# Row units ahead of the routing, the feed-forward input turned into a combine bank, narrower masks, two-tensor clip and scale

## The chip, the cores and the metric

The kernel runs on one NeuronCore of a Trainium2 chip. The metric is the device time of one execution in microseconds (us). Five engines run side by side, each with a queue of its own that it works off in order: TensorE (matrix products into PSUM), VectorE, ScalarE and GpSimd (element-wise work), and SyncE, which here only issues transfers. They wait for one another through semaphores.

## The reference

The input is `x` with 8 batches of 256 rows and 128 columns, and a context of the same shape. Four layers follow one another, each with a residual:

```python
x = x + L0_xattn(layernorm(x), ctx, ctx)      # 16 heads of 8, window: a query sees the keys of its own
                                              # and the previous block of 64 with c >= r and c <= r + 64
x = x + L0_ffn(layernorm(x))                  # 8-bit quantized input, ternary weights 128 -> 512, depthwise
                                              # convolution over 3 rows, silu, quantized again, 512 -> 128
x = x + L1_xattn(layernorm(x), ctx, ctx)      # 16 heads of 64, linear scores (no softmax)
x = x + L1_ffn(layernorm(x))                  # 16 experts, sigmoid gate, 2 of 4 groups, top 4, plus a shared one

def act_quant(x):
    scale = 127.0 / jnp.clip(jnp.max(jnp.abs(x), axis=-1, keepdims=True), 1e-05)
    return jnp.clip(jnp.round(x * scale), -128, 127) / scale
```

## The kernel before

The kernel is written by hand, engine by engine: one function per engine lists its instructions in their order, and `have(engine, name, batch, count)` is a wait on a semaphore. There is no scheduler; the written order is the order on the chip. The batches are pipelined: iteration `t` works on attention 0 of batch `t` (stage 1), on the feed-forward, attention 1 and the experts of batch `t - 1` (stage 2), and prepares batch `t + 1`. A set-up works out products of weights and batch 0's first half; iterations 1 to 6 are full ones (2 to 5 or 6 in a hardware loop), 7 and 8 lack parts. The profile has their instructions by line, the lines of the text below.

Of one full iteration, in the order of TensorE:

- `mix` (L1023) forms the attention-1 matrix from eight products; `key_pair` (L901, L906) writes a mask and the scores of 64 keys, for two halves of the heads, into the banks A0 and A1. ScalarE's `exps` (L598) reads them; `values` (L925) multiplies.
- Between these stand the steps of the feed-forward of batch `t - 1`: `ffn_up` (L962), `ffn_take`, `ffn_conv` and `ffn_silu` on VectorE (L1476, L1483, L1487, L1494), `ffn_turn` (L971), `ffn_quant2` on VectorE (maximum L1500, clip L1503, reciprocal, inverse L1506, scale L1510), `ffn_scale` (L978), `ffn_round2` (L1516, L1522), `ffn_down` (L987), `add2` (L1531).
- `turn3`, `attend` and `route` (L1035, L1043, L1049) turn and multiply the normalized rows for attention 1 and the gate; `logits` (L1055) follows. `VectorE.route` is a chain of some twenty small dependent steps that ends with the combine weights (L1621), which `turn_weights` (L1074) turns.
- `experts` on TensorE: nine blocks of gate and up products (`gate_up`, L1066 and L1067), `combine` (L1086), nine down products (`down`, L1098). Among them stand the eight `row_unit`s of batch `t + 1`: a mask (L876) and sixteen small products (L882), whose row maxima VectorE takes (`row_max`, L1414), and at the end `max_rows` (L890). A row unit needs all rows of Q and K of its batch: they are split in three parts (ScalarE, GpSimd L487 and L491), written to memory and read back by transfers that SyncE issues (L290, L279).
- GpSimd's `weigh` (L510) multiplies the products by the combine weights. VectorE's `norm_apply` (L1389) normalizes with the statistics of which GpSimd makes the inverse root (`norm`, L473 and L476). `finish` (L1635) adds the residual into `y`.

The input of the feed-forward is quantized on VectorE (`ffn_max`, `ffn_quant`, L1449 to L1468), turned by TensorE (`ffn_in`, L945, L949) into bank F0 and read by ScalarE (L604, L607, L610).

## Time and profile before

| | us |
|---|---|
| median of three runs (412.13 to 414.20) | 414.19 |
| profiled execution | 414.31 |
| its span, first to last instruction | 412.5 |
| TensorE busy (86% of the span) | 355.0 |
| VectorE busy (74%) | 304.3 |
| ScalarE busy (47%) | 194.2 |
| GpSimd busy (28%) | 116.8 |

The span runs from the first to the last instruction; around it lie 1.8 us. Times of matmuls include their tail, so a busy TensorE is not one at its peak. In the timeline, a row is a group of like instructions: where it starts, how long it lasts, and in brackets how long the engine was idle before it and who ended that.

### The profile page before, as it was taken

Reading aid. Unit: us, or ns where it says so; the run is one execution under the profiler, and the core shown is the slowest. Engines: PE = TensorE matmul, PEld = TensorE weight load, DVE = VectorE, ACT = ScalarE, POOL = GpSimd, SP = SyncE. Lnnn points to the kernel's source line nnn. Section 1 sums busy time; section 2 is a strip of 40 time slices with the busy share of each in tenths; the row PEclk is TensorE's granted clock in tenths of the full one; section 3 lists DMA queues with packets and bytes.
Section 4 is the critical chain, followed back from the end, with each engine's and each line's share of the span. In section 5 each row is a group of like instructions: output and inputs, shape, how many; then the busy total and the mean of one; then the engine's idle time right before and its main releaser. Section 6 shows DMA issues by size and latency. Waiting matters only on the chain.

```text
span 412.5 us, 14320 instructions
## 1 busy us (share of the span) xinstructions
PE 355.0 (86%) x5508; PEld 268.2 (65%) x5508; DVE 304.3 (74%) x1031; ACT 194.2 (47%) x400; POOL 116.8 (28%) x185
## 2 busy tenths in 40 slices
PE   2959988999998899999998999899999988749586
PEld 1826655776766677767776676667676766537466
DVE  6726859878796887778786878687878777697262
ACT  5504513743583357544764357434843564534023
POOL 3501613231522160325123232305121501106205
PEclk9965996999999999999999999999999999988989
DMA  6662153131013100410022001310040000000000
GB/s 200 184 149 74 53 145 136 41 90 40 3 40 104 40 2 21 118 38 0 14 83 58 21 14 46 78 38 0 28 123 1 0 16 3 2 2 0 14 0 13
DMA packets 21850, 20.94 MB, mean 51 GB/s; under 512 B 4408, under 2 KB 19000, under 8 KB 21816
## 3 DMA queue, kind: packets, MB, share of 16 engines
q1 hardware_dynamic: 21112, 18.06, 15.7%
q10 hardware_dynamic: 704, 2.43, 1.9%
q8 instruction: 22, 0.36, 0.4%
q14 instruction: 12, 0.10, 0.1%
HBM read 16.09 MB, written 4.24 MB: 49 GB/s over the span
## 4 chain that ended last, share of the span: by engine, by line
PE 38%; DVE 29%; issue 16%; POOL 6%; ACT 4%; DVEq 2%; DMA 2%; SPq 2%; POOLq 0%; ACTq 0%
PE F L1098 7%; PE A L882 3%; POOL l_rs_s L476 3%; DVE hc L1483 3%; DVE l_xn_s L1389 3%; PE M L1066 2%; PE A L876 2%; DVE hc L1487 2%; PE F L1066 2%; DVE am L1500 2%; PE M L1067 2%; PE F L1067 2%; DVE rden_s L1430 2%; PE A L901 1%; DVEq L1570 1%
## 5 line engine op out<-in xcount | busy, mean ns | idle before, releaser
L510 POOL TENSOR_TENSOR inter<-inter,cbs 128x256 f32<-128x256 f32 x64 | 45.8, 744 | 90.0 <-ACT cbs L673 90.0
L1414 DVE TENSOR_REDUCE mx<-A 128x4 f32<-128x384 f32 x64 | 35.3, 553 | 15.7 <-PE A L882 15.2
L1098 PE MATMUL F<-md_s,inter 128*128 128x128 f32 x288 | 44.4, 283 | 1.4 <-POOL inter L510 1.3
L1098 PEld LDWEIGHTS F<-md_s,inter 128*128 128x128 f32 x288 | 38.1, 191 | 6.4 <-POOL inter L510 4.3
L598 ACT ACTIVATE PT<-A 128x512 f32<-128x512 f32 x64 | 34.5, 591 | 9.8 <-PE A L906 9.8
L666 ACT ACTIVATE ga<-M 128x256 f32<-128x256 f32 x48 | 18.2, 382 | 37.1 <-PE M L1067 37.1
L1389 DVE TENSOR_SCALAR l_xn_s<-x_s,l_mv_s,l_rs_s 128x128 f32<-128x128 f32 x64 | 24.8, 428 | 12.6 <-POOL l_rs_s L476 12.6
L1066 PE MATMUL M<-x4T,mg_s 128*128 128x256 f32 x96 | 32.8, 424 | 1.1 <-DVE inter L1629 1.1
L473 POOL TENSOR_TENSOR l_ve_s<-l_mv_s,eps 128x2 f32<-128x2 f32 x32 | 6.2, 195 | 96.8 <-DVE l_mv_s L1384 96.8
L487 POOL TENSOR_TENSOR rem<-qk,parts_s 128x512 f32<-128x512 f32 x8 | 9.3, 1163 | 82.2 <-ACT qk L584 82.2
L876 PE MATMUL A<-mask_s,identb 128*128 128x384 bf16 x64 | 22.6, 353 | 10.2 <-issue 4.2
L1067 PE MATMUL M<-x4T,mu_s 128*128 128x256 f32 x96 | 29.3, 387 | 0.0
L882 PEld LDWEIGHTS A<-K,Q 48*32 48x32 bf16 x1024 | 13.8, 96 | 17.9 <-issue 17.9
L882 PE MATMUL A<-K,Q 48*32 48x96 bf16 x1024 | 24.0, 216 | 0.0
L476 POOL TENSOR_TENSOR l_rs_s<-l_ve_s,mhalf 128x2 f32<-128x2 f32 x32 | 22.3, 697 | 3.3 <-POOL l_ve_s L473 1.4
L1629 DVE TENSOR_TENSOR inter<-ga,M 128x256 f32<-128x256 f32 x48 | 19.7, 413 | 2.9 <-ACT ga L666 2.8
L1023 PE MATMUL M<-Z_s,Wq_s 128*128 128x128 f32 x128 | 21.7, 290 | 0.0
L901 PE MATMUL A<-mask_t,identb 128*128 128x512 bf16 x64 | 20.1, 392 | 1.1 <-ACT PT L598 0.7
L1067 PEld LDWEIGHTS M<-x4T,mu_s 128*128 128x128 f32 x96 | 19.0, 198 | 2.9
L617 ACT ACTIVATE hc<-hs,columns_s 128x256 f32<-128x256 f32 x32 | 17.3, 591 | 7.5 <-DVE hs L1476 7.5
L1066 PEld LDWEIGHTS M<-x4T,mg_s 128*128 128x128 f32 x96 | 15.9, 199 | 3.9 <-DVE inter L1629 1.8
L1023 PEld LDWEIGHTS M<-Z_s,Wq_s 128*128 128x128 f32 x128 | 18.0, 200 | 0.6
(268 smaller groups left out, 851.0 us busy)
## 6 DMA issues: line engine op xcount, KB each, us to landing
K<-kd SPq DMA_DIRECT2D x44, 80.0 KB, 2.6
Q<-qd SPq DMA_DIRECT2D x48, 64.0 KB, 2.5
qd<-parts_s SPq DMA_DIRECT2D x24, 64.0 KB, 1.5
kd<-parts_s SPq DMA_DIRECT2D x24, 64.0 KB, 1.6
x_s<-in_x SPq DMA_DIRECT2D x8, 128.0 KB, 2.2
ctxT_s<-in_ctxT SPq DMA_DIRECT2D x8, 128.0 KB, 2.1
ctxn<-in_ctx SPq DMA_DIRECT2D x8, 128.0 KB, 2.1
ctx_all<-in_ctxT SPq DMA_DIRECT2D x1, 1024.0 KB, 6.7
```

The lines of the kernel that those rows point to most:

```text
L476: pool.tensor_tensor(lrs[p][:, :], lve[p][:, :], mhalf[:, :], ALU.pow).then_inc(sem[p + "_rs"], 1)
L510: pool.tensor_tensor(inter[:, c, :], inter[:, c, :], cbs[:, c % 4, :], ALU.mult)\
L598: nc.scalar.activation(PT[:, n % 2, 8 * (k % 2):8 * (k % 2) + 8, :].rearrange("p h q -> p (h q)"), A[k % 2][:, :], ACT.Exp).then_inc(sem[" ...
L876: pe.matmul(bank[:, 0:HG * KT], identb[:, :], mask_s[:, t:t + 1, :].broadcast_to([P, HG, KT]), start=True, stop=False, skip_group_check=True)
L882: tile = pe.matmul(bank[QT * j:QT * j + QT, KT * h:KT * h + KT], Q[r0:r0 + ROWS, HG * j4 + h, q0:q0 + QT], K[r0:r0 + ROWS, HG * j4 + h, q0 ...
L901: pe.matmul(A[half][:, :], identb[:, :], mask_t[:, min(n, 1):min(n, 1) + 1, :].broadcast_to([P, HH, WIN]), start=True, stop=False, skip_gr ...
L1023: pe.matmul(MB[0][:, 0:P], Wq[:, c, :], Z[:, c, :], start=(c == 0), stop=False)
L1066: pe.matmul(bank[:, 0:S], mg[:, c, :], x4T[:, :], start=True, stop=True)
L1067: pe.matmul(bank[:, S:2 * S], mu[:, c, :], x4T[:, :], start=True, stop=True)\
L1098: last = pe.matmul(Y[:, P * t:P * t + P], inter[:, c, P * t:P * t + P], md[:, c, :], start=(c == 0 and t == 0), stop=(c == MC - 1), skip_g ...
L1389: v.tensor_scalar(xn[p][:, t, :], src[:, t, :], lmv[p][:, t, 0:1], lrs[p][:, t:t + 1], ALU.subtract, ALU.mult).then_inc(sem[p + "_xn"], 1)
L1414: v.tensor_reduce(mx[:, HG * hg:HG * hg + HG, t], A[(k + 1) % 2][:, 0:HG * KT] .rearrange("p (h c) -> p h c", c=KT), AX.X, ALU.max).then_i ...
```

## The change

It has six parts.

1. `row_unit` 0 and 1 stand in front of `route` instead of inside `experts`, and their `row_max` in front of the routing chain. The layer-2 normalization moves behind that chain.
2. `ffn_in` turns the quantized input into bank MB2, a bank of the combine weights, earlier in `experts`; its second half, the scale rows, is `ffn_steps`. ScalarE copies both inside its expert loop.
3. `ffn_up` does both halves in the iteration's end (banks F0 and MB2), and VectorE takes both before `finish`; the wait for `out_sb` moves to the second half of `ffn_turn`.
4. Masks: in row units 4 to 7 the mask product leaves out the middle third of the key columns, which the mask does not touch. For key pairs the mask becomes the stationary operand, 64 rows for each half of the heads, and a part of the identity the moving one; GpSimd makes it in six steps instead of three.
5. `ffn_quant2` clips and scales with tensors of constants (`least`, `steps`).
6. In the set-up ScalarE issues the key transfers of batch 1.

Here is TensorE in front of the gate, before (Z_s and BV are of attention 1, l_xn_s the normalized rows, mg_s and mu_s the expert weights):

```order
L1008 MATMUL F<-WkT_s,G 128x512
L934 MATMUL O<-w_s,oT 128x128 x2
L1013 MATMUL F<-BV,GK 64x128 x8
L1049 MATMUL M<-ident,l_xn_s 128x128 x2
L1013 MATMUL F<-BV,GK 64x128 x8
L1055 MATMUL M<-gk_s,x4T 128x16 x2
L1066 MATMUL M<-x4T,mg_s 128x256
L1067 MATMUL M<-x4T,mu_s 128x256
```

And in the changed kernel:

```order
L1044 MATMUL F<-WkT_s,G 128x512
L964 MATMUL O<-w_s,oT 128x128 x2
L1049 MATMUL F<-BV,GK 64x128 x8
L899 MATMUL A<-mask_s,identb 128x384
L910 MATMUL A<-K,Q 32x96 x16
L899 MATMUL A<-mask_s,identb 128x384
L910 MATMUL A<-K,Q 32x96 x16
L1085 MATMUL M<-ident,l_xn_s 128x128 x2
L1049 MATMUL F<-BV,GK 64x128 x8
L1091 MATMUL M<-gk_s,x4T 128x16 x2
L1102 MATMUL M<-x4T,mg_s 128x256
L1103 MATMUL M<-x4T,mu_s 128x256
```

Two row units (mask_s, then K and Q) have come in front of the second turn of l_xn_s.

TensorE at an iteration's end, before (md_s is the down weights, int the quantized input, iv its scale, mx the row maxima, q1T the turned input):

```order
L1098 MATMUL F<-md_s,inter 128x128 x2
L876 MATMUL A<-mask_s,identb 128x384
L882 MATMUL A<-K,Q 32x96 x16
L1098 MATMUL F<-md_s,inter 128x128 x4
L945 MATMUL F<-identb,int 128x128 x2
L949 MATMUL M<-ident,iv 128x128 x2
L890 MATMUL A<-ident,mx 32x128
L1098 MATMUL F<-md_s,inter 128x128 x2
L962 MATMUL F<-q1T,w1q 128x256 x2
L1098 MATMUL F<-md_s,inter 128x128 x2
```

And in the changed kernel:

```order
L974 MATMUL M<-identb,int 128x128 x2
L904 MATMUL A<-mask_s,identb 128x4x2x32
L910 MATMUL A<-K,Q 32x96 x16
L982 MATMUL M<-ident,iv 128x128 x2
L1102 MATMUL F<-x4T,mg_s 128x256
L1103 MATMUL F<-x4T,mu_s 128x256
L1134 MATMUL F<-md_s,inter 128x128 x4
L918 MATMUL A<-ident,mx 32x128
L1134 MATMUL F<-md_s,inter 128x128 x4
L996 MATMUL F<-q1T,w1q 128x256 x2
L996 MATMUL M<-q1T,w1q 128x256 x2
L1134 MATMUL F<-md_s,inter 128x128 x2
```

The turn of `int` stands before the last row unit, the maxima's turn (L918) before the last three down products, and both up products before the last one.

VectorE from the last step of the routing to the quantized input, before (cparts is the split combine weights, inter the expert products, l_st_s and l_mv_s statistics):

```order
L1621 CAST cparts<-cr 128x2x16
L1629 TENSOR_TENSOR inter<-ga,M 128x256
L1414 TENSOR_REDUCE mx<-A 128x4
L1629 TENSOR_TENSOR inter<-ga,M 128x256
L1414 TENSOR_REDUCE mx<-A 128x4
L1381 BN_STATS l_st_s<-x_s 128x6 x2
L1384 BN_AGGR l_mv_s<-l_st_s 128x2 x2
L1629 TENSOR_TENSOR inter<-ga,F 128x256
L1414 TENSOR_REDUCE mx<-A 128x4
L1449 TENSOR_REDUCE am<-l_xn_s 128x2
L1454 TENSOR_SCALAR cl<-am 128x2
```

And in the changed kernel:

```order
L1657 CAST cparts<-cr 128x2x16
L1454 TENSOR_REDUCE mx<-A 128x4 x2
L1665 TENSOR_TENSOR inter<-ga,M 128x256 x2
L1421 BN_STATS l_st_s<-x_s 128x6 x2
L1424 BN_AGGR l_mv_s<-l_st_s 128x2 x2
L1429 TENSOR_SCALAR l_xn_s<-x_s,l_mv_s,l_rs_s 128x128 x2
L1454 TENSOR_REDUCE mx<-A 128x4
L1665 TENSOR_TENSOR inter<-ga,F 128x256
L1489 TENSOR_REDUCE am<-l_xn_s 128x2
L1494 TENSOR_SCALAR cl<-am 128x2
L1496 RECIPROCAL rc<-cl 128x2
```

The normalization (L1429) now stands between the routing and the quantization, and two maxima directly behind the routing.

The diff, cut to what the text speaks of:

```diff
-        mask_t = sb("mask_t", [P, 2, WIN], BF16)
+        mask_t = sb("mask_t", [P, 2, KEYS], BF16)
...
+        least, steps = sb("least", [P, T]), sb("steps", [P, T])
...
+        HB = [F[0], MB[2]]
...
         def up_banks(b):
+            return A if last_batch(b) else HB
+
+        def ffn_banks(b):
+
             return A if last_batch(b) else F
-        def ffn_banks(b):
-
-            return A if last_batch(b) else F
+        def turned_bank(b):
+
+            return A[0] if last_batch(b) else MB[2]
         def scale_bank(b):
-            return A[1] if last_batch(b) else MB[1]
+            return A[1][:, 0:S] if last_batch(b) else MB[2][:, S:2 * S]
...
-                step(pool.affine_select(out=mask_t[:, 0, :], in_=mask_t[:, 0, :], compare_op=ALU.is_ge, fill=MASKED,
-                                        base=-WIN, pattern=[[0, WIN]], channel_multiplier=1))
+                for half in range(2):
+                    m_ = mask_t[HALF * half:HALF * half + WIN, :, :]
+                    step(pool.affine_select(out=m_, in_=m_, compare_op=ALU.is_ge, fill=MASKED, base=0,
+                                            pattern=[[0, 2], [1, KEYS]], channel_multiplier=-1))
+                    step(pool.affine_select(out=m_, in_=m_, compare_op=ALU.is_ge, fill=MASKED, base=WIN,
+                                            pattern=[[0, 2], [-1, KEYS]], channel_multiplier=1))
+                    m_ = mask_t[HALF * half:HALF * half + WIN, 0, :]
+                    step(pool.affine_select(out=m_, in_=m_, compare_op=ALU.is_ge, fill=MASKED, base=-WIN,
+                                            pattern=[[1, KEYS]], channel_multiplier=0))
             def make_pick():
...
             def ffn_in(b):
                 have(act, "q1T_ps", b)
                 have(act, "h_ps", b - 1)
-                nc.scalar.activation(q1T[:, :], ffn_banks(b)[0][:, 0:P].bitcast(BF16), ACT.Copy).then_inc(sem["q1T_sb"], 1)
+                nc.scalar.activation(q1T[:, :], turned_bank(b)[:, 0:P].bitcast(BF16), ACT.Copy).then_inc(sem["q1T_sb"], 1)
                 have(act, "q1b_ps", b)
                 have(act, "h_sb", b - 1)
-                nc.scalar.activation(q1b[:, :], scale_bank(b)[:, 0:S], ACT.Copy).then_inc(sem["q1b_sb"], 1)
+                nc.scalar.activation(q1b[:, :], scale_bank(b), ACT.Copy).then_inc(sem["q1b_sb"], 1)
+
+            def ffn_keep(b):
...
-            for k in range(1, 4):
-                gram_values(0, k)
+            gram_values(0, 1)
+            have(act, "qk_kept", 1)
+            spread_keys(act, 1, 0)
+            have(act, "low_kept", 1)
+            spread_keys(act, 1, 1)
+            gram_values(0, 2)
+            gram_values(0, 3)
             sum_row(0)
...
+                if t == 0:
+                    pe.matmul(bank[:, 0:HG * KT], identb[:, :], mask_s[:, t:t + 1, :].broadcast_to([P, HG, KT]),
+                              start=True, stop=False, skip_group_check=True)
+                else:
+                    edges = bank[:, 0:HG * KT].rearrange("p (h e c) -> p h e c", e=3, c=QT)[:, :, 0:3:2, :]
+                    at_edge = mask_s[:, t:t + 1, :].rearrange("p t (e c) -> p t e c", c=QT)[:, :, 0:3:2, :]
+                    pe.matmul(edges, identb[:, :], at_edge.broadcast_to([P, HG, 2, QT]),
+                              start=True, stop=False, skip_group_check=True)
                 r0 = HALF * half
                 for h in range(HG):
                     for j in range(P // QT):
                 for half in range(2):
                     if n:
                         have(pe, "probs", b, 2 * n - 2 + half)
-                    pe.matmul(A[half][:, :], identb[:, :], mask_t[:, min(n, 1):min(n, 1) + 1, :].broadcast_to([P, HH, WIN]),
+                    qs = slice(HALF * half, HALF * half + WIN)
+                    pe.matmul(A[half][:, :], mask_t[qs, min(n, 1), :],
+                              identb[qs, None, qs].broadcast_to([WIN, HH, WIN]),
                               start=True, stop=False, skip_group_check=True)
                 for h in range(HH):
...
                     have(pe, "probs", b)
                 else:
-                    have(pe, "m_b", b - 1)
-                    have(pe, "p_sb", b)
-                for t in range(T):
-                    last = pe.transpose(ffn_banks(b)[0][:, 0:P].bitcast(BF16)[:, P * t:P * t + P], int1[:, t, :], identb[:, :])
+                    have(pe, "cb_sb", b - 1, 2)
+                for t in range(T):
+                    last = pe.transpose(turned_bank(b)[:, 0:P].bitcast(BF16)[:, P * t:P * t + P], int1[:, t, :], identb[:, :])
                 last.then_inc(sem["q1T_ps"], 1)
+
+            def ffn_steps(b):
                 have(pe, "q1_inv", b)
+                if not last_batch(b):
+                    have(pe, "q1T_sb", b)
                 for t in range(T):
                     last = pe.matmul(scale_bank(b)[:, P * t:P * t + P], iv1[:, t:t + 1].broadcast_to([P, P]), ident[:, :],
                                      start=True, stop=True)
             def ffn_up(b, f):
                 if f == 0:
                     have(pe, "q1T_sb", b)
-                elif last_batch(b):
+                    if not last_batch(b):
+                        have(pe, "m_b", b - 1)
+                        have(pe, "p_sb", b)
+                else:
                     have(pe, "q1b_sb", b)
-                else:
-                    have(pe, "out_sb", b - 1)
                 for i in range(2):
                     c = 2 * f + i
                     last = pe.matmul(up_banks(b)[f][:, S * i:S * i + S], w1q[:, P * c:P * c + P], q1T[:, :],
             def ffn_turn(b):
                 have(pe, "silu", b)
-                for t in range(T):
-                    have(pe, "h_sb", b, t)
+                have(pe, "h_sb", b)
+                for t in range(T):
+                    if t == 1 and not last_batch(b):
+                        have(pe, "out_sb", b - 1)
                     for c in range(HC):
...
                 gate_up(b, 2)
-                scores(1)
+                scores(2)
                 gate_up(b, 3)
-                scores(2)
+                scores(3)
                 gate_up(b, 4)
-                scores(3)
                 turn_weights(b)
                 gate_up(b, 5)
                 combine(b, 0)
                 down(b, 1)
                 gate_up(b, 7)
                 down(b, 2)
+                scores(6)
                 combine(b, 3)
                 down(b, 3)
-                scores(6)
+                if up is not None:
+                    ffn_in(up)
+                scores(7)
+                if up is not None:
+                    ffn_steps(up)
                 gate_up(b, 8)
                 down(b, 4)
-                scores(7)
                 down(b, 5)
-                down(b, 6)
-                if up is not None:
-                    ffn_in(up)
                 if rows is not None:
                     max_rows(rows)
+                down(b, 6)
                 down(b, 7)
                 if up is not None:
                     ffn_up(up, 0)
+                    ffn_up(up, 1)
                 down(b, 8)
             def last_experts(b, n):
                 gate_up(b, 0)
                 ffn_in(n)
+                ffn_steps(n)
                 gate_up(b, 1)
                 ffn_up(n, 0)
...
                     gram_values(t, 2)
+                if nxt:
+                    row_unit(t + 1, 0)
+                    row_unit(t + 1, 1)
                 if stage2:
...
-                v.tensor_scalar(cl2[:, :], am2[:, :], 2 * Q_EPS, None, ALU.max).then_inc(sem["q2_clip"], 1)
+                v.tensor_tensor(cl2[:, :], am2[:, :], least[:, :], ALU.max).then_inc(sem["q2_clip"], 1)
...
+                v.tensor_tensor(s2[:, :], rc2[:, :], steps[:, :], ALU.mult).then_inc(sem["q2_s"], 1)
...
-            def route(b, rows, last=None):
-
-
+            def route(b, last=None):
                 n = [0]
                 between = {7: lambda: gate_by_up(b, 0), 10: lambda: gate_by_up(b, 1),
-                           16: lambda: rows is None or row_max(rows, 0),
-                           18: lambda: gate_by_up(b, 2),
-                           20: lambda: rows is None or row_max(rows, 1)}
+                           18: lambda: gate_by_up(b, 2)}
                 if last is not None:
...
                 if nxt:
-                    norm_apply("l2", x1, t)
+                    row_max(t + 1, 0)
+                    row_max(t + 1, 1)
...
-                    route(t - 1, t + 1 if nxt else None)
-                    for c in (3, 4):
-                        gate_by_up(t - 1, c)
-                        if nxt:
-                            row_max(t + 1, c - 1)
+                    route(t - 1)
+                    if nxt:
+                        row_max(t + 1, 2)
+                        row_max(t + 1, 3)
+                    gate_by_up(t - 1, 3)
+                    gate_by_up(t - 1, 4)
                     if nxt2:
                         front(t + 2)
-                    for c in range(AHEAD, MC):
-                        gate_by_up(t - 1, c)
-                        if nxt:
-                            row_max(t + 1, c - 1)
-                        if nxt2 and c == MC - 2:
-                            front_apply(t + 2)
-                        if stage1 and c == AHEAD:
-                            ffn_max(t)
-                            ffn_quant(t)
+                    if stage1:
+                        norm_apply("l2", x1, t)
+                    if nxt:
+                        row_max(t + 1, 4)
+                    gate_by_up(t - 1, 5)
+                    if stage1:
+                        ffn_max(t)
+                        ffn_quant(t)
+                    if nxt:
+                        row_max(t + 1, 5)
+                    gate_by_up(t - 1, 6)
+                    if nxt:
+                        row_max(t + 1, 6)
+                    if nxt2:
+                        front_apply(t + 2)
+                    gate_by_up(t - 1, 7)
+                    if nxt:
+                        row_max(t + 1, 7)
+                    gate_by_up(t - 1, 8)
                 if nxt:
                     max_parts(t + 1)
                 if nxt:
                     ffn_take(t, 0)
+                    ffn_take(t, 1)
                 if stage2:
                     finish(t - 1)
```

## Rows read from the trace of the kernel before

**Rows 1.** The page's header.

```profile
span 412.5 us, 14320 instructions
```

**Rows 2.** Six steady iterations: total us, then busy us of each engine; means.

```profile
sum 263.14, PE 244.46 PEld 185.78 DVE 209.66 ACT 139.81 POOL 76.40; mean PE 40.74 PEld 30.96 DVE 34.94 ACT 23.30 POOL 12.73
```

**Rows 3.** Timeline, TensorE: start us, us, engine, line, operation, count, idle before.

```profile
157.43 0.39 PE L962 MATMUL F<-q1T,w1q 128*128 128x256 bf16 x2 [0.55 <-DVE y L1635]
...
160.94 0.59 PE L901 MATMUL A<-mask_t,identb 128*128 128x512 bf16 x2
161.47 0.41 PE L906 MATMUL A<-Q,K 50*128 50x64 bf16 x16
...
166.53 0.71 PE L978 MATMUL F<-ident,s 128*128 128x128 f32 x4 [0.41 <-DVE s L1510]
...
178.55 0.44 PE L1049 MATMUL M<-ident,l_xn_s 128*128 128x128 f32 x2 [0.67 <-DVE l_xn_s L1389]
...
182.22 0.33 PE L876 MATMUL A<-mask_s,identb 128*128 128x384 bf16 x1
...
182.76 0.70 PE L1066 MATMUL F<-x4T,mg_s 128*128 128x256 f32 x2
...
185.93 0.34 PE L876 MATMUL A<-mask_s,identb 128*128 128x384 bf16 x1 [0.54 <-DVE mx L1414]
...
188.15 0.31 PE L1074 MATMUL M<-identb,cparts 128*96 128x128 bf16 x2
```

**Rows 4.** Timeline of VectorE, same iteration; last, one line's count, minimum/median/maximum ns.

```profile
158.47 0.87 DVE L1483 SCALAR_TENSOR_TENSOR hc<-hs,columns_s,hc 128x256 f32<-128x256 f32 x2
...
180.31 0.99 DVE L1389 TENSOR_SCALAR l_xn_s<-x_s,l_mv_s,l_rs_s 128x128 f32<-128x128 f32 x2 [1.08 <-POOL l_rs_s L476]
...
185.32 0.55 DVE L1414 TENSOR_REDUCE mx<-A 128x4 f32<-128x384 f32 x1
...
201.68 0.69 DVE L1476 TENSOR_TENSOR hs<-F,q1b 128x512 f32<-128x512 f32 x1 [0.49 <-PE F L962]
202.28 0.87 DVE L1483 SCALAR_TENSOR_TENSOR hc<-hs,columns_s,hc 128x256 f32<-128x256 f32 x2
...
L1468 DVE TENSOR_SCALAR int<-big x8: 294/810/857, 63.2 to 356.7; 128x256 bf16<-128x256 f32 x8
```

**Rows 5.** VectorE beside GpSimd: timeline, then two windows of one line (minimum/median/maximum ns).

```profile
165.25 0.83 DVE L1503 TENSOR_SCALAR cl<-am 128x2 f32<-128x2 f32 x1
...
164.88 1.17 POOL L487 TENSOR_TENSOR rem<-qk,parts_s 128x512 f32<-128x512 f32 x1 [11.65 <-ACT qk L584]
...
166.81 1.16 POOL L491 TENSOR_TENSOR parts_s<-rem,parts_s 128x512 bf16<-128x512 f32 x1 [0.76 <-ACT parts_s L590]
...
193.47 3.58 POOL L510 TENSOR_TENSOR inter<-inter,cbs 128x256 f32<-128x256 f32 x5
...
340.17 0.17 DVE L1503 TENSOR_SCALAR cl<-am 128x2 f32<-128x2 f32 x1
...
L1516 DVE TENSOR_TENSOR th_s<-hc,q2b x2: 680/750/820, 167.7 to 168.4; 128x512 f32<-128x512 f32 x2
...
L1516 DVE TENSOR_TENSOR th_s<-hc,q2b x2: 681/682/684, 342.3 to 342.9; 128x512 f32<-128x512 f32 x2
```

**Rows 6.** Key transfers of a steady and the first iteration, landing, TensorE in the first.

```profile
173.56 0.88 SPq L290 DMA_DIRECT2D K<-kd  x2
...
DMA to landing us min/median/max: 2.3/2.6/2.8
...
87.24 1.81 SPq L290 DMA_DIRECT2D K<-kd  x2
...
90.26 0.44 PE L1049 MATMUL M<-ident,l_xn_s 128*128 128x128 f32 x2 [0.68 <-DVE l_xn_s L1389]
```

**Rows 7.** Timeline of TensorE in the set-up, first row unit of batch 1.

```profile
58.16 0.34 PE L876 MATMUL A<-mask_s,identb 128*128 128x384 bf16 x1 [1.92 <-DMA K<-kd]
```

More of the change, by code:

```diff
@@ L343, in keep, with spread_parts @@
                     .then_inc(sem["low_kept" if part == 2 else "qk_kept"], 16)
-            def spread_parts(b):
+            def spread_parts(b, keys=True):
                 for part in range(PARTS):
@@ L349, in spread_parts @@
                 have(sp, "qk_kept", b)
-                spread_keys(sp, b, 0)
+                if keys:
+                    spread_keys(sp, b, 0)
                 spread_queries(sp, b, 0)
@@ L353, in spread_parts @@
                 spread_queries(sp, b, 1)
-                spread_keys(sp, b, 1)
+                if keys:
+                    spread_keys(sp, b, 1)
             def spread_max(b):
@@ L404, in _ @@
             spread_max(0)
-            spread_parts(1)
+            spread_parts(1, keys=False)
             load_x(2)
@@ L690, in moe @@
                         weights(b, (c - AHEAD) // 2 + 2)
+                    if c == AHEAD + 2 and up is not None:
+                        ffn_in(up)
             def last_moe(b, n):
@@ L1644, in fill_first @@
             def fill_first():
+                put("least", least[:, :], 2 * Q_EPS)
+                put("steps", steps[:, :], 127.0)
                 put("mhalf", mhalf[:, :], -0.5)
@@ L1741, in iteration @@
             def iteration(t, stage1=True, stage2=True, nxt=True, nxt2=True, second=False):
-                if stage1 and stage2:
-                    ffn_take(t - 1, 1)
                 if second:
```

31 lines of the change are left out of this document (13 added, 18 removed).

## The prediction

> **What bounds the kernel now.** I read the page's header first, then the busy time by stretch, the timelines of TensorE, VectorE, GpSimd and SyncE for one steady iteration (158 to 202 us), and at last the set-up. The profiled execution took 414.31 us, its span is 412.5 us [rows 1]; the three runs have a median of 414.19 us, so I work against 414.31 and compare with the same figure.
>
> The span has a set-up up to 70 us, six iterations of one pattern, and two shorter ones at the end. The six take 263.14 us together, 43.86 us each, of which TensorE is busy 40.74 us and VectorE 34.94 us [rows 2]. TensorE looks like the bound, but its queue runs in order and its idle times name what decides. In the iteration shown it waits 0.55 us for VectorE's `y` before the second half of the up projection, 0.41 us for the quantization scale, 0.67 us for the layer-4 norm, 0.54 us for a row maximum [rows 3]; the turned combine weights start at 188.15, on the heels of the last VectorE step of the routing. So an iteration is a relay: feed-forward on VectorE from the convolution (158.47; the next one starts at 202.28 [rows 4]) to the layer-4 turn at 178.55, then routing to 188.15, then a tail. TensorE time alone is worth something only in the tail. I take the three legs in turn, each measured to the start of the next.
>
> **Leg 1, convolution to layer-4 turn.** The masks of the key pairs are two matmuls of 512 columns; the first keys' matmul begins 0.53 us after them (160.94 to 161.47), of which 2 x 512 columns at 2.4 GHz are 0.43 [rows 3]. After the change each mask has 64 rows, one in the upper and one in the lower half of the array. The sixteen key matmuls behind them, which alternate between the same halves, take 0.41 us with their tail, less than 16 x 64 columns in a row (0.43), so halves do overlap. I take 0.21 us off each of four pairs; if they do not overlap it is 0, and if the change of array shape costs another time (0.53 - 0.43 = 0.10) it is 0.10 us worse. Most of this only widens waits that are there: the pair ahead of the scale widens the 0.41, and the first two stand ahead of the VectorE convolution's end. Only the fourth pair feeds exponentials, values and the down projection; I book 0.15 us.
>
> Clip and scale as two-tensor operations: the clip of two elements took 0.83 us at 165.25, while GpSimd's subtraction ran from 164.88 to 166.05; in the last full iteration, without that subtraction, it took 0.17 us [rows 5]. So a one-tensor VectorE operation stands still until GpSimd is done. Does a two-tensor one? The product of `hc` and `q2b`, both in SBUF, took 680 and 820 ns where its first instruction (at 167.7) began during the next GpSimd operation (166.81 to 167.97), and 681 and 684 ns where none ran [rows 5]: it waits too. By this the edit gains nothing. Were it free of the wait, `iv2` behind it is still a one-tensor operation and stands in front of the scale, so the gain would stay under 0.1 us; if that one escaped as well, up to 0.66. I take 0.
> The Trainium skill speaks against this edit in the same sense: its page "SBUF — State Buffer", section "SBUF: two separate sides", says that a VectorE operation with two SBUF inputs also contends for the port pair that VectorE shares with GpSimd, when the GpSimd operation reads SBUF. By that rule the clip keeps its 0.66 us; by the reading that only two-port modes take the pair, it would lose it. The 820 ns agree with the first.
>
> **Leg 2, layer-4 turn to turned combine weights.** Two row units (mask and sixteen small matmuls, 182.22 to 182.76, 0.54 us each [rows 3]) now stand in front of the turn: 1.08 us in place of a wait of 0.67, so the turn is 0.4 us late. They need all rows of Q and K. The last key transfer is issued at about 174.0 and is there 2.3 to 2.8 us later, at 176.8 at the latest; TensorE gets there at 178.55 - 0.67 = 177.9, 1.1 us after [rows 3, 6]. The routing on VectorE began behind the layer-2 normalization (180.31 to 181.30, stretched by GpSimd, and 1.08 us idle before it [rows 4]). That is moved behind the routing; two maxima of some 0.5 us each (0.55 with the tail) go into that idle time. The logits, 0.4 late, now set the start, at about 181.3. The chain loses the two maxima, 1.0 us, of which I count 0.3 as latency that they covered between dependent steps: it ends 0.7 - 0.1 = 0.6 us earlier. TensorE has in this leg 0.54 of wait and 1.08 of row units less, so it arrives first (186.6 against 187.5) and waits 0.9 us. Gain 0.6 us.
>
> **Leg 3, the tail.** The matmuls are the same; four masks of row units shrink from 384 to 256 columns, 4 x 0.053 = 0.21 us at 2.4 GHz, which the up projection's second half (0.22) uses up. Both halves now stand ahead of the last down projection, and both are taken before `y`: the idle 0.49 us of VectorE before the second one (201.68) goes [rows 4], and with the maxima's turn two down projections earlier VectorE starts on them about 0.35 us sooner. Gain 0.84 us. Against it: the layer-2 normalization now lies ahead of maximum and quantization, which come 0.4 us later, into GpSimd's weighing (from 193.47 without a gap [rows 5]). The last step of the quantization took 0.29 us at its fastest and 0.81 at the median, held by the same wait [rows 4]. Six one-tensor steps are now open to it. TensorE's input turn is wanted at about 194.8 and my quantization ends at 194.3 without more waits; one to two held steps, 0.7 to 1.3 us, leave 0.2 to 0.8 us that TensorE waits. I take 0.4.
>
> Per iteration 0.15 + 0.6 + 0.84 - 0.4 = 1.2 us; at best 0.15 + 0.6 + 0.84 = 1.6 (2.2 if the clip lost its 0.66 as well); at worst, without the masks and with all of 1.1 us held, 0.6 + 0.84 - 1.1 = 0.3.
>
> **The first of the six is different.** There SyncE issued slowly: the last two key transfers took 1.81 us to issue, so the second starts at about 88.6 and, with up to 2.8 us to landing, is there at 91.3, while TensorE has reached the new place of row unit 0 by 89.6 [rows 6]. Before, it read those rows only behind two expert blocks. Now TensorE stands 1.7 us, with the turn, the gate logits and all behind it: turn 1.7 + 0.4 = 2.1 us late in place of 0.4. That iteration loses 0.5 us instead of gaining 1.2.
>
> **Set-up.** TensorE waits 1.92 us for the rows of batch 1 [rows 7]. SyncE issued four key transfers, six query transfers and two more keys in a row; now ScalarE issues the keys behind its second gram copy, beside SyncE. Without six issues of 0.44 us [rows 6], 2.6 us, in SyncE's queue the rows land before TensorE comes, and the 1.92 us go; the key masks add about 0.5 us (the two later pairs at 0.21 each and some of the second). Behind it VectorE's maxima and quantization move up as a whole. 2.4 us; 0 if ScalarE's transfers crowd SyncE's so that they land together at the old time. The three further GpSimd mask steps come ahead of the first row units, while TensorE waits for the transfers of Q and K anyhow: 0. Were that cover gone, three steps at no more than the longest GpSimd operation seen here, 1.17 us [rows 5], would cost up to 3.5 us. The two last iterations have key pairs in one of them: 0.2.
>
> Sum: 5 x 1.2 - 0.5 + 2.4 + 0.2 = 8.1 us; 414.3 - 8.1 = 406.2 us.
>
> **Rivals.**
> - Better: the quantization meets few GpSimd operations, or the clip does escape. 5 x 1.8 + 2.4 + 0.2 = 11.6, 402.7 us. For it: the slack of 0.5 us ahead of the input turn. Chance 0.18.
> - VectorE becomes the bound of the tail: nearly every moved one-tensor step is held, and the row maximum that the last row unit waits for comes late as well. 5 x 0.3 - 1.0 + 2.0 + 0.2 = 2.7, 411.6 us. For it: the pair of layer-2 normalizations took 0.99 us beside a single GpSimd operation [rows 4], and the weighing is eight. Chance 0.17.
> - Slower: the row units' new place meets the transfers in every iteration, not in the first alone. The wait starts to count once the rows land after 177.9, and the gain of 1.2 is used up when they are some 1.2 us later than that, at 179.1. If SyncE's slow issuing of the first iteration (1.81 us for two transfers against 0.88 [rows 6]) returns in each and the transfers lengthen with it, rows land 4 us later, at 180.4; each of six iterations then loses 180.4 - 179.1 = 1.3 us: 414.3 + 7.8 - 2.6 = 419.5 us. Against it: steady iterations issue at the same pace each time. Chance 0.06.
> - The edits do not reach the end: each leg's gain is swallowed by another wait, 413.5 us. Chance 0.05.
> The forecast has 0.54.
>
> This kernel's time can be told from no change at 0.5%, 2 us. Faster by more: 0.54 + 0.18 + most of the third case, 0.87 with rounding; within 0.5%: 0.06; slower: 0.07. The range reaches into the better and the weaker case: 401.5 to 411.
>
> **What would show it.** Right: an interval between convolutions near 42.6 us; TensorE waiting about 0.9 us for the combine weights and no longer for `y`; a wait of some 1.7 us before the first row unit of the first iteration alone; a clip still near 0.8 us; the key masks 0.3 us before their keys instead of 0.53. Wrong: intervals of 43.5 us and TensorE idle before the input turn or the last row unit (then VectorE bounds the tail), or row unit 0 waiting for a transfer in every iteration.

## The result: 412.4 us where 406.2 was forecast, and where the rest stayed

Over 20 runs each the changed kernel has a median of 412.41 us (407.07 to 418.50), the one before 414.27 (412.13 to 416.96). The ratio is 0.991, 95% interval 0.988 to 0.993, 3.9 us. That is faster, but 406.2 was forecast, and 412.4 lies above the range. The ratio leaves out as slow the eight runs of the changed kernel that lie over 1.5% above its fastest, 414.75 to 418.50; over all twenty the medians differ by 1.9 us only. The profiled run (417.44 us, span 415.7) is one of the eight; the rows below show two waits in it that the change brought, with a fall of the clock behind each. I read a second profile beside it, of the same kernel at 411.56 us ("again" below, span 409.8).

First the starts of the convolution on VectorE, which part one iteration from the next (start us, us, engine, line, operation). The changed kernel at 417.44 us:

```profile
70.36 0.89 DVE L1523 SCALAR_TENSOR_TENSOR hc<-hs,columns_s,hc 128x256 f32<-128x256 f32 x2
...
118.82 0.87 DVE L1523 SCALAR_TENSOR_TENSOR hc<-hs,columns_s,hc 128x256 f32<-128x256 f32 x2
166.15 0.87 DVE L1523 SCALAR_TENSOR_TENSOR hc<-hs,columns_s,hc 128x256 f32<-128x256 f32 x2
208.88 0.87 DVE L1523 SCALAR_TENSOR_TENSOR hc<-hs,columns_s,hc 128x256 f32<-128x256 f32 x2
...
294.34 0.87 DVE L1523 SCALAR_TENSOR_TENSOR hc<-hs,columns_s,hc 128x256 f32<-128x256 f32 x2
336.48 0.87 DVE L1523 SCALAR_TENSOR_TENSOR hc<-hs,columns_s,hc 128x256 f32<-128x256 f32 x2
```

The second start of the kernel before, then the second and third of the changed kernel at 411.56 us:

```profile
113.88 0.87 DVE L1483 SCALAR_TENSOR_TENSOR hc<-hs,columns_s,hc 128x256 f32<-128x256 f32 x2
```

```profile
114.86 0.87 DVE L1524 SCALAR_TENSOR_TENSOR hc<-hs,columns_s,hc 128x256 f32<-128x256 f32 x2
...
158.77 0.87 DVE L1524 SCALAR_TENSOR_TENSOR hc<-hs,columns_s,hc 128x256 f32<-128x256 f32 x2
```

By these starts (the first of the kernel before is at 70.32) this is what each part of the program took, in us, and what it gained against the kernel before:

| part | before | forecast gain | at 417.44 | gain | at 411.56 | gain |
|---|---|---|---|---|---|---|
| set-up | 70.32 | 2.4 | 70.36 | 0.0 | 70.25 | 0.1 |
| iteration 1 | 43.56 | -0.5 | 48.46 | -4.9 | 44.61 | -1.1 |
| iteration 2 | 44.59 | 1.2 | 47.33 | -2.7 | 43.91 | 0.7 |
| iterations 3 to 5 | 131.41 | 3.6 | 128.19 | 3.2 | 128.20 | 3.2 |
| iteration 6 | 43.58 | 1.2 | 42.14 | 1.4 | 42.14 | 1.4 |
| the end | 79.04 | 0.2 | 79.22 | -0.2 | 80.69 | -1.7 |
| sum | 412.5 | 8.1 | 415.7 | -3.2 | 409.8 | 2.7 |

The steady iterations 3 to 5 come near what was forecast (1.08 us each, 1.2 was said). Iterations 1 and 2 and the set-up do not.

TensorE of the changed kernel, at 417.44 us, in front of the routing in iterations 1 and 2, then the same products and the combine weights in 3 and the first keys of the next; then windows (us, busy us and count of each engine, granted clock, share and GB/s of the DMA engines):

```profile
92.27 0.34 PE L899 MATMUL A<-mask_s,identb 128*128 128x384 bf16 x1 [2.11 <-DMA K<-kd]
...
93.84 1.98 PE L1049 MATMUL F<-BV,GK 128*64 128x128 f32 x16
...
139.86 0.34 PE L899 MATMUL A<-mask_s,identb 128*128 128x384 bf16 x1 [1.90 <-DMA K<-kd]
...
186.69 1.09 PE L1049 MATMUL F<-BV,GK 128*64 128x128 f32 x16
...
194.93 0.31 PE L1110 MATMUL M<-identb,cparts 128*96 128x128 bf16 x2 [0.90 <-DVE cparts L1657]
...
209.20 0.39 PE L930 MATMUL A<-identb,mask_t 64*128 64x512 bf16 x2 [0.22 <-DMA Q<-nhl]
209.43 0.40 PE L936 MATMUL A<-Q,K 50*128 50x64 bf16 x16
...
90.00:95.00 5.00, 2.89 (x52) 1.95 (x50) 2.53 (x9) 0.98 (x2) 1.71 (x4) 0.86 0.27 65
95.00:100.00 5.00, 5.00 (x20) 4.04 (x17) 1.89 (x14) 1.18 (x3) 0.00 (x0) 0.50 0.16 50
100.00:105.00 5.00, 4.61 (x50) 3.01 (x50) 4.02 (x25) 1.53 (x4) 0.00 (x0) 0.96 0.01 3
```

Row unit 0 waits for the K rows in both iterations. Right behind the wait the granted clock is 0.50, the level of 1.2 GHz, from about 94 to 100 us: the same sixteen products (L1049) take 1.98 us there and 1.09 in iteration 3. TensorE counts as fully busy meanwhile (5.00 of 5.00 us from 95 to 100), and the busy share alone would hide the loss. The kernel before has 1.00 in every window from 75 to 165 us. The key masks now start 0.23 us ahead of their keys, where it was 0.53 [rows 3]: by this the two halves of the array overlap.

Why the rows come late is in SyncE's issues (the same profile):

```profile
81.07 1.81 SPq L348 DMA_DIRECT2D kd<-parts_s  x1
82.98 1.77 SPq L296 DMA_DIRECT2D K<-kd  x4
84.79 4.39 SPq L285 DMA_DIRECT2D Q<-qd  x6
89.23 0.88 SPq L296 DMA_DIRECT2D K<-kd  x2
...
128.32 1.82 SPq L344 DMA_DIRECT2D qd<-parts_s  x1
...
130.95 3.11 SPq L296 DMA_DIRECT2D K<-kd  x4
...
175.66 0.32 SPq L344 DMA_DIRECT2D qd<-parts_s  x1
...
176.67 1.71 SPq L296 DMA_DIRECT2D K<-kd  x4
178.42 2.73 SPq L285 DMA_DIRECT2D Q<-qd  x6
```

From iteration 3 on six query transfers take 2.73 us to issue and one write 0.32 to 0.43. In iterations 1 and 2 two single issues in each, here a write of K and one of the query transfers, then a write of Q and one of the key transfers, take 1.4 to 1.7 us more. They did so before too, in iteration 1 ([rows 6], 1.81 for two) and in iteration 2 (4.04 for six, below); there the rows were wanted later. The places differ from profile to profile.

```profile
127.14 4.04 SPq L279 DMA_DIRECT2D Q<-qd  x6
```

The slow issues coincide with transfers of instructions, which the profile counts on a DMA queue of their own (packets, MB, share; the changed kernel):

```profile
q8 instruction: 22, 0.36, 0.4%
```

In the changed kernel's trace packets of 16 KB on this queue start, among others, at 76.8, 81.2, 87.3, 128.2 and 132.4 us, and each overlaps one of the slow issues of SyncE (in the rows that begin at 76.83, 81.07, 84.79, 128.32 and 130.95). Over all seventeen profiles, from 30 us on, 137 of SyncE's 139 issues that took over 0.8 us overlap such a packet, and 154 of the other 2785 do. No run changed the loading of instructions alone, so this is a coincidence in time, but a tight one.

### The profile page after: what moved, and what is told of

Its sections match the earlier page's. It is cut to its first block, busy times and chain, and to the rows that moved or that the text cites. A ratio compares the mean times of both kernels' runs of the same rounds, so it can differ in the third digit from the quotient of the medians.

```text
span 415.7 us, 14342 instructions
## 1 busy us (share of the span) xinstructions
PE 354.8 (85%) x5508; PEld 275.1 (66%) x5508; DVE 310.8 (75%) x1033; ACT 194.8 (47%) x400; POOL 118.1 (28%) x188
## 4 chain that ended last, share of the span: by engine, by line
PE 36%; DVE 27%; issue 15%; ACT 5%; DMA 5%; SPq 4%; POOL 3%; DVEq 2%; ACTq 1%; POOLq 0%
PE F L1134 4%; PE F L1049 3%; PE A L910 3%; DMA K<-kd 2%; DVE hc L1523 2%; PE M L1102 2%; DVE mx L1454 2%; PE F L1044 2%; DVE hc L1527 2%; PE M L1103 2%; DVE l_xn_s L1429 2%; DVE inter L1665 2%; PE A L899 2%; SPq L285 1%; SPq L296 1%
## 5 line engine op out<-in xcount | busy, mean ns | idle before, releaser
L1454 DVE TENSOR_REDUCE mx<-A 128x4 f32<-128x384 f32 x64 | 34.2, 550 | 15.3 <-PE A L910 15.2
L1134 PE MATMUL F<-md_s,inter 128*128 128x128 f32 x288 | 42.5, 281 | 1.8 <-POOL inter L521 1.8
L1102 PE MATMUL M<-x4T,mg_s 128*128 128x256 f32 x96 | 34.6, 445 | 1.1 <-DVE inter L1665 1.1
L1103 PE MATMUL M<-x4T,mu_s 128*128 128x256 f32 x96 | 31.3, 411 | 0.0
L1429 DVE TENSOR_SCALAR l_xn_s<-x_s,l_mv_s,l_rs_s 128x128 f32<-128x128 f32 x64 | 26.4, 454 | 6.2 <-POOL l_rs_s L487 6.1
L1103 PEld LDWEIGHTS M<-x4T,mu_s 128*128 128x128 f32 x96 | 20.0, 209 | 3.3
L1059 PE MATMUL M<-Z_s,Wq_s 128*128 128x128 f32 x128 | 20.7, 292 | 0.0
L1102 PEld LDWEIGHTS M<-x4T,mg_s 128*128 128x128 f32 x96 | 17.2, 213 | 4.3 <-DVE inter L1665 1.8
L1049 PE MATMUL F<-BV,GK 128*64 128x128 f32 x256 | 19.3, 298 | 0.0
L899 PE MATMUL A<-mask_s,identb 128*128 128x384 bf16 x32 | 11.3, 353 | 9.1 <-DMA K<-kd 5.0
```

The lines of the kernel that those rows point to most:

```text
L1049: last = pe.matmul(bank[D1 * odd:D1 * odd + D1, P * i:P * i + P], GK[:, D1 * h:D1 * h + D1], BV[:, h, :], start=True, stop=True, skip_grou ...
L1059: pe.matmul(MB[0][:, 0:P], Wq[:, c, :], Z[:, c, :], start=(c == 0), stop=False)
L1102: pe.matmul(bank[:, 0:S], mg[:, c, :], x4T[:, :], start=True, stop=True)
L1103: pe.matmul(bank[:, S:2 * S], mu[:, c, :], x4T[:, :], start=True, stop=True)\
L1134: last = pe.matmul(Y[:, P * t:P * t + P], inter[:, c, P * t:P * t + P], md[:, c, :], start=(c == 0 and t == 0), stop=(c == MC - 1), skip_g ...
L1429: v.tensor_scalar(xn[p][:, t, :], src[:, t, :], lmv[p][:, t, 0:1], lrs[p][:, t:t + 1], ALU.subtract, ALU.mult).then_inc(sem[p + "_xn"], 1)
```

## The experiments

Theory A: the moved row units stand, in TensorE's ordered queue, behind transfers that are issued slowly in iterations 1 and 2, and the wait is followed by matmuls at the lower clock. Theory B: the moved quantization and feed-forward input cost there, whatever the row units do.

**The same kernel again.**

> The changed kernel once more, as the measure for the others of this group. Both theories: about 412 us, scattered from 407 to 418. If theory A holds, its first and second full iterations (from one start of the convolution to the next) again take 46 to 48 us where the granted clock falls behind the wait for the K rows, and less where it doesn't.

Median 411.56 us (7 runs), ratio 0.9915 (0.988 to 0.995). The expectation had allowed for both cases, and this profile is the milder one: the waits were 1.18 and 1.11 us, the clock stayed at 1.00 behind both, and the iterations took 44.61 and 43.91.

```profile
91.20 0.34 PE L900 MATMUL A<-mask_s,identb 128*128 128x384 bf16 x1 [1.18 <-DMA K<-kd]
...
90.00:95.00 5.00, 3.82 (x62) 2.89 (x61) 2.78 (x12) 1.72 (x4) 1.57 (x3) 1.00 0.15 42
95.00:100.00 5.00, 5.00 (x52) 3.36 (x50) 4.39 (x32) 1.53 (x4) 0.00 (x0) 1.00 0.14 42
```

**Row units late in iterations 1 and 2 only.** Iteration 2 is written out ahead of the loops of TensorE and VectorE, and `is_late` holds for iterations 1 and 2.

```diff
-                if nxt:
+                late = is_late(t)
+                if nxt and not late:
                     row_unit(t + 1, 0)
                     row_unit(t + 1, 1)
...
+                if late:
+                    scores(0)
                 gate_up(b, 2)
-                scores(2)
+                scores(1 if late else 2)
```

> The changed kernel, but in iterations 1 and 2 row units 0 and 1 and their maxima stand behind the routing as before. Theory A (the transfers of the K rows are issued slowly in the first two iterations, so TensorE stands 2.1 and 1.9 us in front of the routing, and its granted clock then falls to the lower level for some 5 us): no wait for K over 0.3 us, intervals of 42.7 to 44 us in place of 48.5 and 47.3, the whole 403 to 408 us. Theory B (the new order of the routing, the quantization and the feed-forward input costs in the first two iterations, whatever the row units do): intervals stay near 47 us and the whole stays at 411 to 413 us.

407.72 us, ratio 0.984 (0.981 to 0.987). Twice more it stood beside other kernels, as their measure: 407.44 (0.981) and 408.08 (0.984); all 16 runs lie between 405.94 and 409.98. Iterations 1 and 2 take 43.23 and 42.49 us, no wait for K is left in front of the routing, and the clock is 1.00:

```profile
89.91 0.44 PE L1091 MATMUL M<-ident,l_xn_s 128*128 128x128 f32 x2 [0.68 <-DVE l_xn_s L1441]
...
95.00:100.00 5.00, 4.84 (x67) 3.02 (x65) 4.64 (x25) 1.53 (x4) 0.00 (x0) 1.00 0.02 4
```

B is excluded: the moved quantization and feed-forward input are still in place. This version beats both kernels.

**The control: iteration 2 written out, nothing moved.**

> The changed kernel with iteration 2 written out ahead of the loop on TensorE and VectorE, nothing moved: the control for the kernel whose iterations 1 and 2 differ. Both theories: 412 us, within 1.5 us of the changed kernel. If the first pass over fresh code is what costs, iteration 3 becomes slow too and the whole is 414 to 417.

409.30 us (5 runs, 407.41 to 412.77), 0.990 (0.987 to 0.994), at one with the changed kernel. Iteration 3 isn't slow (42.73). The waits in its profile were 0.87 and 0.47 us, so it also shows the changed kernel at its best, 407.41 us. Against this control the late row units are worth 1.6 us in the median, and the two sets of runs overlap; the next kernel separates them.

Writing iteration 2 out has an effect of its own, on SyncE, whose instructions are the same. In all nine profiles of kernels that do it, the four key transfers take 2.3 to 3.0 us to issue in iteration 3, in place of 1.70 to 1.72 in the eight others, and the queue of instructions has 28 packets instead of 22. The rows are of iteration 3 in the kernel with late row units and in this control, then the control's packets:

```profile
166.14 2.47 SPq L302 DMA_DIRECT2D K<-kd  x4
```

```profile
166.36 2.70 SPq L296 DMA_DIRECT2D K<-kd  x4
...
q8 instruction: 28, 0.46, 0.5%
```

So the slow issue goes with code that another engine runs for the first time, and not only with SyncE's own. In iteration 3 the rows' spare time all but hides it.

**Row units late everywhere.**

> The changed kernel with row units 0 and 1 and their maxima behind the routing in every iteration; all else as changed. Theory A: the first two iterations at 43 to 44 us, the steady ones at 43.3 (the prediction put 0.6 us of the gain on this part), the whole 406 to 410 us, so still faster than the changed kernel. Theory B: the first two stay at 47, the whole 413 to 415 us.

407.73 us, 0.984 (0.982 to 0.986). Nothing is written out here, and the five runs (407.06 to 408.41) all lie below the seven of the changed kernel beside them (408.79 to 413.36). Iterations 43.27, 43.34, then 43.06. So the move is worth 0.33 us in a steady iteration beside the other edits, and over the whole program it costs more than it brings. By its iterations this kernel should be some 2 us slower than the one with late row units in 1 and 2 alone; its profile started the first convolution 1.4 us earlier (68.53 against 69.91), and the medians (407.73, 407.72) don't tell the two apart.

**The row units' move alone, on the kernel before.**

> The kernel before with nothing but row units 0 and 1 and their maxima moved in front of the routing. Theory A: steady interval 43.2 to 43.5 us in place of 43.8, but waits of 1 to 2 us for the K rows in iterations 1 and 2, which then take 44.5 us each where the clock holds and 47 or more where it falls, so the whole 412 to 417 us and scattered more widely than before. Theory B (the loss in the first two iterations comes from the other parts): 411 to 412.5 us and no wait in iterations 1 and 2.

415.06 us (10 runs), ratio 1.0006 (0.998 to 1.003): no gain. The steady interval falls by 0.6 us, to 43.18; iteration 1 waits 1.45 us for K at 91.26 and takes 46.80, its clock at 0.50 from 94 to 100. B named the other parts; they are absent here and the loss is there. The layer-2 normalization keeps its place ahead of the routing in this kernel.

```profile
91.26 0.34 PE L876 MATMUL A<-mask_s,identb 128*128 128x384 bf16 x1 [1.45 <-DMA K<-kd]
...
94.00:96.00 2.00, 2.00 (x10) 1.61 (x7) 0.37 (x3) 0.79 (x2) 0.00 (x0) 0.50 0.69 196
```

**A wait made on purpose in the steady iterations.** Two kernels, with 4 and with 7 small transfers in front of the Q and K rows in iterations 2 to 5:

```diff
+                if not isinstance(b, int):
+                    for j in range(7):
+                        sp.dma_start(spare[j], identb[:, :]).then_inc(sem["extra"], 16)
```

> The changed kernel with 4 further small transfers (identb to a spare place in memory) issued by SyncE ahead of the Q and K rows in iterations 2 to 5, so some 1.7 us of issuing. Steady iterations had about 0.9 us of room between the landing of the last K rows and the first row unit, so TensorE should wait some 0.8 us. Theory A (a wait of about 2 us in front of the routing is what lets the granted clock fall): clock stays at the upper level, steady interval 43.3 to 43.9 us. Rival C (the cost lies in the first pass over fresh code, not in the wait): the same, so this run alone doesn't tell; it is the lower step of two.

> The same with 7 further transfers in iterations 2 to 5, some 3 us of issuing, so a wait of about 2 us in the steady iterations. Theory A: the granted clock falls to the lower level for some 5 us behind each such wait, and the steady interval is 46 to 48 us. Rival C (the wait costs its own length and the clock fell in the first iterations for another reason): clock at the upper level throughout, steady interval 44.5 to 45 us.

The whole took 416.36 and 430.38 us (one run each). In iterations 3 to 5, with 4 TensorE waits 0.76 us and the interval is 43.58, 0.85 more than 42.73. With 7 it waits 2.15 to 2.31 us and the interval is 47.74 to 47.87, 5.0 to 5.1 more: each wait costs itself and 2.8 us again. (In iteration 2, where the slow issues come on top, the waits were 2.77 and 4.23 us and the intervals 49.37 and 49.79.) The first lines are of the kernel with 4, the others of that with 7.

```profile
182.42 0.34 PE L908 MATMUL A<-mask_s,identb 128*128 128x384 bf16 x1 [0.76 <-DMA K<-kd]
...
185.00:190.00 5.00, 5.00 (x54) 3.82 (x54) 3.58 (x27) 2.19 (x6) 0.00 (x0) 1.00 0.27 79
```

```profile
185.74 0.34 PE L908 MATMUL A<-mask_s,identb 128*128 128x384 bf16 x1 [2.19 <-DMA K<-kd]
...
185.00:190.00 5.00, 4.26 (x55) 3.10 (x56) 1.11 (x2) 0.91 (x2) 1.55 (x3) 0.68 0.26 79
190.00:195.00 5.00, 5.00 (x31) 3.90 (x31) 2.76 (x19) 1.27 (x5) 0.00 (x0) 0.64 0.00 0
195.00:200.00 5.00, 4.54 (x60) 3.03 (x52) 4.67 (x25) 1.53 (x5) 0.00 (x0) 1.00 0.00 0
```

Iterations 3 to 5 had no slow clock in any of the sixteen other profiles, so the wait brings the clock down, and rival C falls as the reason for that. The Trainium skill, page "TensorE: Matmul & The Clock Gate", section "HAM oscillation — how this bites in real kernels", describes matmuls that start slow again after each wait for a transfer; the traces here agree for the waits of 1.9 us and more, and behind the wait of 0.76 us the clock stayed up.

**The K rows of batch 1 issued by SyncE again.**

```diff
-            spread_parts(1, keys=False)
+            spread_parts(1)
```

> The kernel with row units late in iterations 1 and 2, and the K rows of batch 1 issued by SyncE again, not by ScalarE. The prediction put 1.9 us of gain on that edit; the profile of the changed kernel shows each transfer landing 3.9 to 5.3 us after its issue in place of 2.5, and the first row unit of batch 1 at the same 58.06 us. Theory D (two queues at once only share the same DMA engines, so the edit gives nothing): within 1 us of the kernel it is made from. Theory E (the edit gains, and something else in the set-up gives it back): 1.5 to 2.5 us slower.

> The same with the K rows of batch 1 issued by SyncE, in more rounds, as the first measurement left a range from 0 to 4 us. Theory D (two queues share the same DMA engines and the rows land at the same time): within 0.5 us of the kernel beside it. Theory E (the edit gains as predicted): 1.5 to 2.5 us slower.

409.60 us beside 407.44, then 409.15 beside 408.08; all 10 runs have a mean of 409.2, the 16 of the kernel with ScalarE's issue 407.8, so 1.4 us with a standard error of 0.5, between D and E. But the profiles show nothing gained up to the first convolution: it starts at 69.81 and 69.73 with SyncE's issue, at 69.91, 71.83 and 69.66 with ScalarE's. The first row unit, which waits for the rows, started at 56.93 and 57.38 with SyncE's issue, at 57.57, 58.96 and 57.27 with ScalarE's. The runs differ in the mean granted clock, 0.944 against 0.950 with ScalarE's issue; where in the program that arises is not shown. A window, the six issues (ns, first to last start) and the time from issue to landing of the K rows in the set-up, of the kernel before, then of the changed one:

```profile
50.00:56.00 6.00, 5.94 (x174) 5.20 (x163) 3.20 (x11) 1.25 (x3) 0.31 (x2) 1.00 0.41 108
...
L290 SPq DMA_DIRECT2D K<-kd x6: 318/422/1342, 48.4 to 55.7; - x6
DMA to landing us min/median/max: 2.4/2.5/3.4
```

```profile
50.00:56.00 6.00, 5.57 (x173) 4.85 (x166) 3.02 (x9) 1.11 (x2) 0.00 (x0) 1.00 0.82 139
...
58.06 0.34 PE L899 MATMUL A<-mask_s,identb 128*128 128x384 bf16 x1 [0.98 <-DMA K<-kd]
...
L296 ACTq DMA_DIRECT2D K<-kd x6: 308/440/626, 49.9 to 52.7; - x6
DMA to landing us min/median/max: 3.6/3.9/5.3
```

The last key transfer is issued 3 us earlier (52.7 in place of 55.7), but the DMA engines' share doubles and a key transfer lands 3.6 to 5.3 us after its issue, against 2.4 to 3.4. The first row unit starts at 58.06, where it started at 58.16 [rows 7]. The Trainium skill, page "DMA: Bandwidth & Descriptors", section "Issuing engines are not separate DMA queues", says that transfers of all issuing engines run on the same 16 DMA engines and interleave, and that a second issuer saves only issuing time; the landing times here agree.

**Clip and scale with one tensor again; the old masks.**

> Row units late in iterations 1 and 2, and clip and scale of the second quantization as tensor_scalar again. The prediction put nothing on that edit, as both forms wait beside GpSimd's elementwise work: steady interval 42.7 to 42.8 us, clip 0.8 to 0.95 us. The rival (the two-tensor forms saved time elsewhere): 43.0 or more.

408.31 us (one run), steady interval 42.75 us, the clip 0.90 at the median with one tensor, 0.89 with two. No effect, as forecast. In the changed kernel the clip beside GpSimd's subtraction, whose row stands first, and in the seventh iteration without it:

```profile
215.30 1.16 POOL L498 TENSOR_TENSOR rem<-qk,parts_s 128x512 f32<-128x512 f32 x1 [9.64 <-ACT qk L595]
...
215.59 0.89 DVE L1543 TENSOR_TENSOR cl<-am,least 128x2 f32<-128x2 f32 x1
...
343.19 0.16 DVE L1543 TENSOR_TENSOR cl<-am,least 128x2 f32<-128x2 f32 x1
```

> The changed kernel with the masks of before (all 128 rows for the keys, all 96 columns for the row units). The prediction put 0.15 us an iteration on them: steady interval 42.8 to 43.0 us. The rival (the masks carry more, as they stand in front of waits that end with TensorE itself): 43.2 or more.

415.69 us (one run), interval 43.00 us: the masks are worth 0.27 an iteration, where 0.15 was said. Its iteration 1 waited 1.33 us, the clock fell behind it, and the iteration took 48.17. The set-up, without GpSimd's three further mask steps, is no shorter (first convolution at 70.77).

**An earlier routing.** These two are built on the kernel with late row units in 1 and 2. From iteration 3 on row unit 1 stands behind the turn, and the last of the products L1049 behind the logits; in the second form the products of experts 0 and 1 also move, to places 10 and 14 of the routing.

> A version meant to beat both: row units late in iterations 1 and 2, and from iteration 3 on TensorE does row unit 0, the turn for the routing, row unit 1, the logits, and only then the last product of the values, so that the routing on VectorE starts about 0.9 us earlier (it idled 1.04 us for the logits at 187.64) and TensorE's 0.9 us wait for the combine weights closes. If TensorE's work behind that wait is what sets the interval, it falls from 42.73 to 41.8 to 42.1 us in the four iterations concerned and the whole is 403 to 405 us; if VectorE's work behind the routing is full anyway, the interval stays at 42.5 or above and the whole near 407.

> The version that routes earlier, with the products of experts 0 and 1 moved from places 7 and 10 to 10 and 14 of the routing in iterations 3 to 5. In the profile of its first form VectorE's routing began 0.7 us earlier but stood 0.64 us behind the product of expert 0, which ScalarE had not made ready. If that took the gain, the steady interval is 42.0 to 42.4 us and TensorE's wait for the combine weights is under 0.2 us, the whole 405 to 407. If the interval stays at 42.8, TensorE's or VectorE's work after the combine weights bounds the iteration, and an earlier routing is worth nothing.

The first form misses: 408.73 us, interval 42.88, as VectorE stood 0.64 us at place 7 for ScalarE. The second has 42.46 and TensorE waits 0.24 us for the weights in place of 0.9; 407.63 us, not to be told from 407.7, where 405 to 407 was expected. Of 0.66 us of wait removed, 0.27 reach the end of a steady iteration. A wait on the busiest engine is worth little where other waits stand behind it.

## Why the prediction was wrong

- Leg 1: the clip edit gives 0, as said. The masks give 0.27, where 0.15 was said.
- Leg 2: 0.6 was said. The rows alone give 0.62 on the kernel before, but the leg also counted on the normalization's move, which is not in that run. Beside the other edits the rows' move gives 0.33. TensorE waits 0.9 us for the combine weights in the steady iterations, as said.
- Leg 3: 0.44 was said. Late everywhere against before is 0.74, of which 0.27 are masks; 0.47 are left for the input's early turn and the normalization's move together. No run has either alone, and the parts do not add up (0.62, 0.27 and 0.47 make 1.36, measured are 1.08), so how near the single legs came is in part luck. The sum of the three, 1.2 against 1.08, stands.
- **"The first of the six is different" is the step that failed**, three times over. It saw the slow issues and put the wait at 1.7 us (2.11 and 1.18 measured), but booked it as that wait alone: behind a wait of 2 us the clock falls and costs 2.8 more. It held the second iteration to be steady, from one steady and one first iteration read; its rows are as late (waits of 1.90 and 1.11), and the kernel before had shown a slow issue there (4.04 us at 127.14). And a single profile gave the slow issues as a constant; they differ from run to run, which goes with the changed kernel's spread over 11 us where the one before has 5. With both waits and both falls iterations 1 and 2 lose 7.6 us against a forecast gain of 0.7; with the waits alone, 0.4. Of the 6.2 us between forecast and median, 3.8 go when the row units stand late (411.56 to 407.73).
- **The set-up's 2.4 us** failed by the bound that the text named for it, "if ScalarE's transfers crowd SyncE's so that they land together at the old time". Of its terms 1.9 was the wait; it shrank by 0.94, but TensorE came 0.84 later (at 57.08 in place of 56.24), and the rows landed no earlier. Whether the edit brings some 1.4 us elsewhere stays open: the times say so, no profile shows where. A part of this term is chance, too: over the thirteen profiles with ScalarE's issue the first convolution starts between 68.5 and 71.8 us.
- The end: 0.2 said. In the fifteen profiles that have the changed end it took 78.6 to 80.7 us, by where the clock falls in it; before, 79.04. Nothing can be told.
- The rival "row units meet the transfers in every iteration" had the wait and the wrong place: it happens in two of six. Its price was 1.3 us in each; with the fall of the clock it was 4.9 and 2.7 in the slower profile.

## What to carry to other kernels

Before a unit that waits for a transfer is moved ahead in an ordered queue, read the landing in every iteration that differs: here iterations 1 and 2 issued more slowly than the rest. Price a long wait of the matmul engine with the slow matmuls behind it (here 2.8 us behind waits of 2.15 to 2.31), and look for them in the granted clock, not in the busy share. Where an edit gains in the steady state and loses at the edges, take it out at the edges: here that is worth 3.8 us on the changed kernel beside it. Taking it out everywhere was worth as much, so the steady gain of 0.33 us is not seen in the whole.

## What was not expected of the hardware

- No wait of up to 1.2 us in front of the routing (ten in these profiles, 0.17 to 1.18) was followed by the lower clock; all of 1.9 us and more (2.11, 1.90, 2.77, 4.23, and 2.15 to 2.31 three times) were. Between, it went both ways: 1.37 and 1.70 without, 1.33 and 1.45 with.
- SyncE's single issue of 0.32 to 0.44 us took 0.8 to 2.0 in some places of iterations 1 and 2 and up to 2.7 in the set-up, at another instruction each time, in the kernel before as well. After iteration 2 it happened in the nine profiles with iteration 2 written out, once in each and in iteration 3, and nowhere else. These are the times at which instructions were being transferred; a run that varies that alone was not made.
